# Constants in one array by partition, and small steps placed in the gaps of the first layernorm

## The chip, the cores and the metric

The kernel runs on all eight cores of one Trainium2 chip. The cores don't talk to each other. The metric is the device time of the slowest core, in microseconds (us). A core has five engines, each with an instruction queue of its own: TensorE (PE, with its weight loads as PEld), VectorE (DVE), ScalarE (ACT), GpSimd (POOL) and SyncE (SP, which only issues transfers here). Engines wait for each other by semaphores.

## What is computed

Two gated layers over `x` (2 x 1024 x 2048). The first is a product of the quantised layernorm of x with the quantised context; the second is a product with a weight matrix that is looked up from bit planes. Cut to what matters:

```python
def fake_quant(x, s, z):
    q = clip(round(x / s + z), 0, 255)
    return (q - z) * s

n = layernorm(x)
x = x + tanh(g_xattn) * (fake_quant(n, s1, z1) @ fake_quant(ctx, s2, z2))
n = layernorm(x)
idx = sum(bit p of qweight << p for p in range(4))      # one code of 4 bits for each weight
w = take_along_axis(lut4, idx, axis=1)                  # (2048 out, 2048 in)
x = x + tanh(g_ffn) * (n @ w.T + bias)
```

(The reference also has a second table with eight bits for rows whose norm is over a threshold; the rows here are normalised and lie under it, and the kernel computes the four-bit case.)

## The kernel before

Each core takes 512 rows of x (four tiles of 128, `t` = 0 to 3) and half of the output columns of the second layer. `xs` holds the four x tiles of 128 x 2048.

**First layer.** VectorE takes the statistics of a tile (`x_stats`, L764 and L766) and then, in `normal_q1`, makes scale and shift of the quantisation from mean and variance: a chain of 128x1 steps, each of which waits for the one before by a semaphore of VectorE's own (`after(step(...))`), with one square root that ScalarE makes (`root`, L410). Tiles 0 and 1 have a chain each, tiles 2 and 3 share the third. The results are `lq`; I call them lq(0), lq(1) and lq(2, 3). Then ScalarE writes the quantised rows (`scale`, L436; tile 3 is done by GpSimd in two halves, L362 and L364), TensorE transposes them (`q1_fill`, L878, two fills of 8 blocks for a tile), and ScalarE copies them out of PSUM (`q1_copy`, L442). The context is 2048 x 2048. It is taken in four chunks of 512 columns, c = 0 to 3, and each chunk in four pieces of 512 rows (j), 1 MB each: `load_ctx` issues a transfer, `ctx_scale` (L465, on ScalarE) quantises the piece, and `x1_piece(c, j, tiles)` (L983) multiplies it with the tiles of a pair: p0 is tiles 0 and 1, p1 is tiles 2 and 3. `row_sums` (L886), `r_high`, `r_subtract` (L892) and `r_low` make a correction for the zero points, which the last piece of each chunk adds (L981). `x1_add(c, t)` (L791, on VectorE) adds a finished block of 128 x 512 to xs.

**Weights.** The second layer's weights are made in 16 units. For each, GpSimd (and ScalarE for some) computes eight leaves (`leaf`, L343 and L423), each a line of two table entries over bit 0 of the codes; VectorE then selects among them by the other three bits: one mask (L708) and seven selects (L729). Bit 0 of four units is made at once by `bit0(g)`, eight steps on VectorE (L695). TensorE transposes a finished unit (`w_fill`, L907); ScalarE (`w_high`, `w_low`) and TensorE (`w_subtract`, L914) split it into two halves of 16 bits. The selects are a generator, `selects`, and `some(k)` does the next k steps of it between VectorE's other work (a mask or a select each).

**Second layer.** `mean_n` and `normal_n` make the second layernorm on VectorE from sums and from squares (ScalarE), GpSimd scales the rows (`n_rows`, L377), TensorE and ScalarE transpose and split them (`n_fill` L932, `n_subtract`, `n_high`, `n_low`), and `ffn_pair` and `ffn` (L995 to L997, L1015 to L1017) multiply. The results leave through `y_scale` and `out_add`.

**The order is written out by hand.** Each engine's queue is the order of the calls in its block. Transfers all go through SyncE's queue in this order: the six scalars (L282), the table (L283), the first bit planes (L286), x tiles 0 and 1, context piece 0, x tiles 2 and 3, the other three context pieces, the bias (L301), then planes and context in turn. The lines around the change, of VectorE:

```python
            selects = units()
            bit0(0)
            tanh_used()
            x_stats(0)
            normal_q1(1, slice(0, 1))
            x_stats(1)
            normal_q1(2, slice(1, 2))
            some(1)
            x_stats(2)
            x_stats(3)
            normal_q1(3, slice(2, 4))
            some(12)
            x1_chunk(0)
```

`tanh_used` is three steps: TFN (128x1, L680), ro (128x8, L681) and ALPHA (128x1, two inputs in SBUF, L683). `zero_points` on GpSimd waits for ALPHA.

Of the kernel before, what the change touches and what calls it, by code (L numbers as in the profile page):

```python
# [25 lines left out]
P = 128  # L26
# [57 lines left out]
def act_leaves(n):  # L84

    return (0, 3) if n >= 9 else (0,) if n == 0 else ()
# [25 lines left out]
def build(nc, x, ctx, par6, qplanes, lut4, bias, out):  # L112
    es = ExitStack()
    with es:
# [11 lines left out]
        q_v = qplanes.rearrange("(t p) b w -> p t (b w)", p=P)  # L126
# [27 lines left out]
        par = sb("par", [P, 6], F32)  # L154
# [29 lines left out]
        lut = sb("lut", [P, OT, LEVELS], F32)  # L184
# [3 lines left out]
        bia = sb("bia", [P, OT], F32)  # L188
# [13 lines left out]
        par_in, lut_in, bias_in = sem("par_in"), sem("lut_in"), sem("bias_in")  # L202
# [78 lines left out]
        def _(sp):  # L281
            sp.dma_start(par[:, :], par6.partition_broadcast(P)).then_inc(par_in, 16)  # L282
            sp.dma_start(lut[:, :, :], lut4.rearrange("(t p) v -> p t v", p=P)).then_inc(lut_in, 16)  # L283

            def load_planes(g):
                sp.dma_start(qw[:, g % 2].rearrange("p t b w -> p t (b w)"), q_v[:, 2 * g:2 * g + 2]).then_inc(qw_in[g % 2], 16)  # L286
# [14 lines left out]
            sp.dma_start(bia[:, :], bias.rearrange("(t p) -> p t", p=P), allow_slow_non_contiguous=True).then_inc(bias_in, 16)  # L301
# [103 lines left out]
        def _(act):  # L405
# [133 lines left out]
            ctx_scale(0, 2)  # L539
            r_high()  # L540
            ctx_scale(0, 3)
# [51 lines left out]
            act.wait_ge(bias_in, 16)  # L593
# [25 lines left out]
        def _(dve):  # L619
# [20 lines left out]
            dve.wait_ge(par_in, 16)  # L640
# [20 lines left out]
            dve.wait_ge(lut_in, 16)  # L661
# [23 lines left out]
            def bit0(g):  # L685
# [82 lines left out]
            def root_of(n, t, between=lambda: None):  # L768

                between()  # L770
                dve.wait_ge(root_ready, n)
                after(step(V.reciprocal(lnp[:, INV, t], ln[:, ROOT, t])))
                after(step(V.tensor_tensor(ln[:, HALF, t], ln[:, NEG_VAR, t], lnp[:, INV, t], ALU.mult)))
                after(step(V.tensor_tensor(lnp[:, ERR, t], ln[:, HALF, t], lnp[:, INV, t], ALU.mult)))
                after(step(V.tensor_scalar(ln[:, GAIN, t], lnp[:, ERR, t], 0.5, 1.5, ALU.mult, ALU.add)))
                after(step(V.tensor_tensor(lnp[:, RSTD, t], ln[:, GAIN, t], lnp[:, INV, t], ALU.mult)))

            def normal_q1(n, t, between=lambda: None):
# [55 lines left out]
            some(12)  # L834
# [3 lines left out]
            dve.wait_ge(bias_in, 16)  # L838
# [27 lines left out]
        def _(pe):  # L866
# [262 lines left out]
def declare_and_build(nc):  # L1129
# [5 lines left out]
    par6 = given("par6", (6,))  # L1135
    planes = given("planes", (COLS, 4, WORDS), I32)
    lut4 = given("lut4", (COLS, LEVELS))
    bias = given("bias", (COLS,))
    out = nc.dram_tensor("out", (COLS, TOK), F32, kind="ExternalOutput").ap()
    build(nc, x, ctx, par6, planes, lut4, bias, out)  # L1140
# [34 lines left out]
```

## Time and profile before

| | us |
|---|---|
| median of three runs (230.43 to 233.87) | 232.07 |
| the profiled execution | 232.1 |
| its span, first to last instruction, on the slowest core (5) | 230.1 |
| spans of the eight cores | 226.8 to 230.1 |
| TensorE busy, of the span | 195.2 |
| VectorE busy | 201.6 |
| GpSimd busy | 162.1 |
| ScalarE busy | 137.3 |

All times below count from the first instruction of the span, on core 5 unless another is named. An instruction's row has its start, its duration, engine, line, operation, the tiles out<-in with their shape, and how many were merged; where the engine had been idle, the idle time before it and what ended it follow in brackets. Merged rows show the time from the first start to the last end. The two idle ends of a kernel like this one are its beginning, where everything waits for loads, and its end; in the middle one asks which engine waits least. DMA share is that of the core's 16 transfer engines.

### The profile page before, as it was taken

How to read it: one execution, taken by the hardware profiler on the slowest of the kernel's cores; microseconds unless marked ns; L12 is line 12 of the kernel's file. 1: busy time of each engine (PE TensorE's matmuls, PEld its weight loads, DVE VectorE, ACT ScalarE, POOL GpSimd, SP SyncE). 2: the span in 40 equal slices, each digit the busy share in tenths (PEclk: the TensorE clock that was granted, in tenths of full speed). 3: DMA queues.
4: the chain of work that ended last, by engine and by line, in shares of the span. 5: the costliest groups of instructions: out<-in, count | busy, mean ns of one | idle time of the engine just before them, and what ended most of it. 6: DMA issues, size and time to landing. Idle time of an engine off the chain costs nothing.

```text
span 230.1 us, 3205 instructions; the slowest of 8 cores (226.8 to 230.1 us)
## 1 busy us (share of the span) xinstructions
PE 195.2 (85%) x1122; PEld 112.7 (49%) x1122; DVE 201.6 (88%) x314; ACT 137.3 (60%) x136; POOL 162.1 (70%) x149
## 2 busy tenths in 40 slices
PE   0004979999999999987997599999999999599994
PEld 0003546454444545655894489745554545145441
DVE  3998899689998999969889999999999999797921
ACT  8438696997886935776338558453627422537230
POOL 8593099946766884699599997993979777684000
PEclk9999999999999999997999999999999999799999
DMA  4999989899999200000000101010010100000011
GB/s 70 320 336 328 340 264 286 253 249 306 336 346 290 87 4 0 3 0 3 0 3 0 45 0 48 0 46 4 0 46 0 48 0 0 12 35 29 20 46 46
DMA packets 13507, 24.45 MB, mean 106 GB/s; under 512 B 2736, under 2 KB 3760, under 8 KB 12976
## 3 DMA queue, kind: packets, MB, share of 16 engines
q1 hardware_dynamic: 13488, 24.19, 33.4%
q8 instruction: 13, 0.21, 0.4%
q14 instruction: 6, 0.05, 0.1%
HBM read 22.09 MB, written 2.10 MB: 105 GB/s over the span
## 4 chain that ended last, share of the span: by engine, by line
PE 39%; DVE 28%; POOL 13%; issue 11%; DMA 3%; ACT 3%; SPq 1%; DVEq 0%; POOLq 0%; ACTq 0%
PE acc L983 23%; DVE leaf L729 18%; POOL leaf L343 11%; DVE st L764 4%; DMA xs<-x 3%; PE acc L1015 3%; PE acc L1017 3%; PE acc L1016 3%; PE tp L907 3%; DVE mk L708 2%; POOL q_area L377 2%; PE tp L914 1%; PE acc L981 1%; ACT leaf L423 1%; ACT area L465 1%
## 5 line engine op out<-in xcount | busy, mean ns | idle before, releaser
L343 POOL TENSOR_SCALAR leaf<-b,lutd,lut 128x1024 f32<-128x1024 uint8 x113 | 133.9, 1195 | 27.9 <-DVE leaf L729 24.7
L729 DVE COPY_PREDICATED leaf<-mk,leaf 128x1024 f32<-128x1024 uint8 (+2 forms) x120 | 143.2, 1236 | 5.7 <-ACT leaf L423 2.8
L983 PE MATMUL acc<-area,q_area 128*128 128x512 f16 x256 | 61.9, 387 | 0.6 <-ACT area L465 0.5
L983 PEld LDWEIGHTS acc<-area,q_area 128*128 128x128 f16 x256 | 25.2, 99 | 29.9 <-issue 1.7
L465 ACT ACTIVATE area<-area,par,der 128x2048 uint8<-128x2048 f32 x16 | 33.2, 2090 | 3.5 <-DMA area<-ctx 3.5
L481 ACT ACTIVATE area<-tp 128x1024 f16<-128x1024 f32 (+2 forms) x10 | 8.5, 853 | 34.0 <-PE tp L907 34.0
L1015 PE MATMUL acc<-area 128*128 128x512 f16 x64 | 25.0, 390 | 2.7 <-ACT q_area L503 2.7
L1016 PE MATMUL acc<-area 128*128 128x512 f16 x64 | 24.8, 387 | 0.0
L1017 PE MATMUL acc<-area 128*128 128x512 f16 x64 | 24.8, 387 | 0.0
L423 ACT ACTIVATE leaf<-b,lut,lutd 128x1024 f32<-128x1024 uint8 x15 | 17.8, 1231 | 2.8 <-DVE b L695 2.8
L995 PE MATMUL acc<-area,wT_lower 128*128 128x256 f16 x64 | 18.2, 285 | 1.2 <-ACT area L515 1.2
L878 PE MATMUL acc<-ident,area 128*128 128x128 f16 x32 | 3.1, 266 | 18.1 <-ACT area L436 18.1
L996 PE MATMUL acc<-area,wT_lower 128*128 128x256 f16 x64 | 18.3, 286 | 0.0
L997 PE MATMUL acc<-area,wT_lower 128*128 128x256 f16 x64 | 18.2, 285 | 0.0
L907 PE MATMUL tp<-ident,leaf 128*128 128x128 f32 x128 | 16.9, 273 | 1.2 <-DVE leaf L729 1.2
L791 DVE SCALAR_TENSOR_TENSOR xs<-acc,der,xs 128x512 f32<-128x512 f32 x16 | 11.8, 749 | 6.5 <-PE acc L983 6.5
L907 PEld LDWEIGHTS tp<-ident,leaf 128*128 128x128 f32 x128 | 15.0, 141 | 4.4 <-DVE leaf L729 1.6
L708 DVE TENSOR_TENSOR mk<-qw,mk 128x768 int32<-128x768 int32 x16 | 15.4, 960 | 0.4
L377 POOL TENSOR_SCALAR q_area<-xs,lnx 128x1024 f32<-128x1024 f32 x8 | 9.5, 1196 | 6.9 <-DVE lnx L821 4.6
L1017 PE MATMUL acc<-area,wT_lower 128*128 128x512 f16 x32 | 12.1, 379 | 0.0
L1016 PE MATMUL acc<-area,wT_lower 128*128 128x512 f16 x32 | 12.1, 379 | 0.0
L1015 PE MATMUL acc<-area,wT_lower 128*128 128x512 f16 x32 | 12.1, 379 | 0.0
(119 smaller groups left out, 255.6 us busy)
## 6 DMA issues: line engine op xcount, KB each, us to landing
area<-ctx SPq DMA_DIRECT2D x16, 1024.0 KB, 10.4
xs<-x SPq DMA_DIRECT2D x4, 1024.0 KB, 13.1
out<-q_area SPq DMA_DIRECT2D x8, 256.0 KB, 2.2
qw<-planes SPq DMA_DIRECT2D x4, 256.0 KB, 6.1
lut<-lut SPq DMA_DIRECT2D x1, 64.0 KB, 3.7
par<-par SPq DMA_DIRECT2D x1, 3.0 KB, 3.0
bia<-bias SPq DMA_DIRECT2D x1, 4.0 KB, 14.5
```

The costliest lines, as they stand in the source:

```text
L343: G.tensor_scalar(leaf[:, i] if i else first_leaf(n), b0_bytes(n), lutd[:, n // 2, i:i + 1], lut[:, n // 2, 2 * i:2 * i + 1], ALU.mult, AL ...
L423: A.activation(first_leaf(n) if i == 0 else leaf[:, i], b0_bytes(n), ACT.Identity, bias=lut[:, n // 2, 2 * i:2 * i + 1], scale=lutd[:, n / ...
L465: A.activation(q2_bytes[:, c % 2, j * KP:(j + 1) * KP, :, 0], ctx_st[:, j], ACT.Relu, bias=par[:, Z2:Z2 + 1], scale=der[:, RS2:RS2 + 1]).t ...
L708: V.tensor_tensor(mk_words[:, :, :, :], words, bits, ALU.bitwise_and).then_inc(masks_made, 1)
L729: V.copy_predicated(L[dst][:, part], mk_bytes[:, bit - 1, part], L[src][:, part]).then_inc(selected, 1)
L907: last = T.matmul(w_banks(v)[:, i], first_leaf(n)[:, k * P:(k + 1) * P], ident32[:, :], start=i == 0, stop=True, is_transpose=True, skip_g ...
L983: last = T.matmul(bank(c, t), q1T[:, t, k], q2[:, c % 2, k], start=k == 0, stop=k == KT - 1)
L995: T.matmul(acc[:, o, m], w[:, 0], nT[:, k, 0, m], start=k == 0, stop=False)
L996: T.matmul(acc[:, o, m], w[:, 0], nT[:, k, 1, m], start=False, stop=False)
L1015: T.matmul(dst, w[:, 0], nT[:, k, 0], start=k == 0, stop=False)
L1016: T.matmul(dst, w[:, 0], nT[:, k, 1], start=False, stop=False)
L1017: last = T.matmul(dst, w[:, 1], nT[:, k, 0], start=False, stop=k == KT - 1)
```

## The change

**Loads.** The host hands over the table, the six scalars and the bias as one array of 128 x 142, a row for each partition (the scalars repeated), and the bit planes by partition too. One transfer replaces three; the waits `par_in`, `lut_in` and `bias_in` become one, `const_in`.

**VectorE.** `bit0(0)` no longer runs ahead of the first statistics: its eight steps are drawn one at a time in the gaps of the first chain, after `shift`, after each of the five steps of `root_of`, after MEAN_R, the rest at the end. The three tanh steps go into the gaps of the second chain in the same way. The single select step after the second chain moves behind the third (`some(1)`, `some(12)` become `some(13)`). Later, one step moves between `x1_add(3, 2)` and `x1_add(3, 3)`.

**GpSimd and ScalarE.** Leaf 0 of unit 0 moves from ScalarE to GpSimd. ScalarE's order up to chunk 0 is new, and so is TensorE's.

```diff
 def act_leaves(n):
-    return (0, 3) if n >= 9 else (0,) if n == 0 else ()
+    return (0, 3) if n >= 9 else ()
...
+        const = sb("const", [P, OT * LEVELS + 6 + OT], F32)
+        lut = const[:, 0:OT * LEVELS].rearrange("p (t v) -> p t v", v=LEVELS)
+        par = const[:, OT * LEVELS:OT * LEVELS + 6]
+        bia = const[:, OT * LEVELS + 6:]
...
-            sp.dma_start(par[:, :], par6.partition_broadcast(P)).then_inc(par_in, 16)
-            sp.dma_start(lut[:, :, :], lut4.rearrange("(t p) v -> p t v", p=P)).then_inc(lut_in, 16)
+            sp.dma_start(const[:, :], consts).then_inc(const_in, 16)
...
-            sp.dma_start(bia[:, :], bias.rearrange("(t p) -> p t", p=P), allow_slow_non_contiguous=True).then_inc(bias_in, 16)
...
             top_slot(0)
-            act.wait_ge(par_in, 16)
+            act.wait_ge(const_in, 16)
             A.activation(der[:, TX:TX + 2], par[:, 4:6], ACT.Tanh).then_inc(tanh_ready, 1)
             top_slot(1)
-            act.wait_ge(lut_ready, 1)
-            leaves(0)
             root(1, slice(0, 1))
             scale(0)
             root(2, slice(1, 2))
...
             scale(1)
             ctx_scale(0, 0)
             q1_copy(2)
+            q1_copy(3)
             root(3, slice(2, 4))
-            q1_copy(3)
+            ctx_scale(0, 1)
             scale(2)
-            ctx_scale(0, 1)
+            ctx_scale(0, 2)
             q1_copy(4)
             q1_copy(5)
             q1_copy(6)
             q1_copy(7)
-            ctx_scale(0, 2)
+            ctx_scale(0, 3)
             r_high()
-            ctx_scale(0, 3)
             r_low()
...
-            def tanh_used():
+            def tanh_steps():
                 dve.wait_ge(tanh_ready, 1)
-                after(step(V.tensor_scalar(col(TFN), col(TF), 1.0 / NSCALE, None, ALU.mult)))
+                a = step(V.tensor_scalar(col(TFN), col(TF), 1.0 / NSCALE, None, ALU.mult))
+                yield
+                after(a)
                 a = step(V.tensor_scalar(ro[:, 0], rmax[:, 3], col(TFN), None, ALU.mult))
+                yield
                 after(a)
                 V.tensor_tensor(col(ALPHA), col(SS), col(TX), ALU.mult).then_inc(der_ready, 1)
+                yield
...
-            def root_of(n, t, between=lambda: None):
+            def root_of(n, t, between=lambda: None, aside=lambda: None):
+
+                def chain(inst):
+                    a = step(inst)
+                    aside()
+                    after(a)
 
                 between()
                 dve.wait_ge(root_ready, n)
-                after(step(V.reciprocal(lnp[:, INV, t], ln[:, ROOT, t])))
...
+                chain(V.reciprocal(lnp[:, INV, t], ln[:, ROOT, t]))
+                chain(V.tensor_tensor(ln[:, HALF, t], ln[:, NEG_VAR, t], lnp[:, INV, t], ALU.mult))
+                chain(V.tensor_tensor(lnp[:, ERR, t], ln[:, HALF, t], lnp[:, INV, t], ALU.mult))
+                chain(V.tensor_scalar(ln[:, GAIN, t], lnp[:, ERR, t], 0.5, 1.5, ALU.mult, ALU.add))
+                chain(V.tensor_tensor(lnp[:, RSTD, t], ln[:, GAIN, t], lnp[:, INV, t], ALU.mult))
...
             selects = units()
-            bit0(0)
-            tanh_used()
             x_stats(0)
-            normal_q1(1, slice(0, 1))
+            normal_q1(1, slice(0, 1), bit0_steps(0))
             x_stats(1)
-            normal_q1(2, slice(1, 2))
-            some(1)
+            normal_q1(2, slice(1, 2), tanh_steps())
             x_stats(2)
             x_stats(3)
             normal_q1(3, slice(2, 4))
-            some(12)
+            some(13)
             x1_chunk(0)
...
-            x1_chunk(3, PAIRS[1])
+            x1_add(3, 2)
+            some(1)
+            x1_add(3, 3)
             mean_n(PAIRS[1])
-            some(5)
+            some(4)
             normal_n(5, PAIRS[1], lambda: None)
...
                 q1_fill(n)
             x1_piece(0, 0, p0)
             row_sums(p0)
+            x1_piece(0, 1, p0)
             q1_fill(4)
             q1_fill(5)
             q1_fill(6)
-            x1_piece(0, 1, p0)
+            x1_piece(0, 2, p0)
             q1_fill(7)
-            x1_piece(0, 0, p1)
-            x1_piece(0, 1, p1)
+            x1_piece(0, 0, p1[:1])
+            x1_piece(0, 1, p1[:1])
+            x1_piece(0, 0, p1[1:])
             row_sums(p1)
-            x1_piece(0, 2, p0)
+            x1_piece(0, 1, p1[1:])
             r_subtract()
             x1_piece(0, 2, p1)
             x1_piece(0, 3, p0)
```

## Rows read from the trace of the kernel before

**Rows 1.** TensorE's waits, 32 to 99 us, then 99 us to the end (total, times, longest).
```profile
PE acc L983 <- ACT area L465: 0.5, 1, 0.5
...
PE acc L1015 <- ACT q_area L503: 2.7, 1, 2.7
```
**Rows 2.** The cores: span and mean granted clock of TensorE.
```profile
core 0: 226.8 us, clock 0.999
...
core 5: 230.1 us, clock 0.983
```
**Rows 3.** Busy time of 104 to 112 us: PE, PEld, DVE, ACT, POOL, granted clock.
```profile
104.00:112.00 8.00, 6.77 (x46) 5.21 (x45) 7.35 (x17) 4.23 (x8) 5.42 (x5) 0.79 0.01 2
```
**Rows 4.** Timeline of SyncE's queue: the table's issue.
```profile
1.17 0.42 SPq L283 DMA_DIRECT2D lut<-lut  x1
```
**Rows 5.** Transfers that began in 1.5 to 3.75 us, then in 30 to 33 us.
```profile
DMA packets 1190, 0.09 MB, mean 41 GB/s; under 512 B 1167, under 2 KB 1190, under 8 KB 1190
...
DMA packets 1379, 0.49 MB, mean 163 GB/s; under 512 B 1054, under 2 KB 1232, under 8 KB 1379
```
**Rows 6.** Timeline of VectorE up to lq(2, 3).
```profile
6.87 1.66 DVE L695 SCALAR_TENSOR_TENSOR b<-qw,mk 128x128 int32<-128x128 int32 x8
...
8.89 1.04 DVE L683 TENSOR_TENSOR der<-der 128x1 f32<-128x1 f32 x1
10.20 2.48 DVE L764 BATCH_NORM_STATS2 st<-xs 128x6 f32<-128x512 f32 x4 [0.27 <-DMA xs<-x]
...
13.51 0.17 DVE L772 RECIPROCAL mk<-ln 128x1 f32<-128x1 f32 x1 [0.27 <-ACT ln L410]
...
14.82 0.28 DVE L786 TENSOR_SCALAR lq<-mk,der,par 128x1 f32<-128x1 f32 x1
...
19.63 0.28 DVE L786 TENSOR_SCALAR lq<-mk,der,par 128x1 f32<-128x1 f32 x1
19.82 0.95 DVE L708 TENSOR_TENSOR mk<-qw,mk 128x768 int32<-128x768 int32 x1
...
28.06 0.28 DVE L786 TENSOR_SCALAR lq<-mk,der,par 128x2 f32<-128x2 f32 x1
```
**Rows 7.** Timeline of VectorE: a tensor_scalar from SBUF to SBUF beside a leaf.
```profile
102.95 0.62 DVE L806 TENSOR_SCALAR square_rest<-squares 128x2 f32<-128x2 f32 x1
```
**Rows 8.** Timeline of GpSimd: leaves, and the wait ahead of scale(3).
```profile
8.73 8.25 POOL L343 TENSOR_SCALAR leaf<-b,lutd,lut 128x1024 f32<-128x1024 uint8 x7 [2.46 <-DVE b L695]
...
28.44 1.20 POOL L362 TENSOR_SCALAR unread<-xs,lq 128x1024 int16<-128x1024 f32 x1 [8.80 <-DVE lq L786]
...
98.82 10.60 POOL L343 TENSOR_SCALAR leaf<-b,lutd,lut 128x1024 f32<-128x1024 uint8 x9
```
**Rows 9.** Timeline of ScalarE: two copies, a row scale, a context scale.
```profile
18.42 1.94 ACT L442 ACTIVATE q_area<-acc 128x1024 f16<-128x1024 f16 x2 [0.20 <-PE acc L878]
20.25 2.10 ACT L436 ACTIVATE area<-xs,lq 128x2048 uint8<-128x2048 f32 x1
22.23 2.09 ACT L465 ACTIVATE area<-area,par,der 128x2048 uint8<-128x2048 f32 x1
```
**Rows 10.** Timeline of TensorE in chunk 0, up to w_fill(0).
```profile
22.40 1.89 PE L878 MATMUL tp<-ident,area 128*128 128x128 f16 x16 [3.16 <-ACT area L436]
...
34.86 3.62 PE L983 MATMUL acc<-area,q_area 128*128 128x512 f16 x16
38.31 1.91 PE L886 MATMUL tp<-q_area,ones 128*128 128x256 f16 x16
...
44.09 0.39 PE L981 MATMUL acc<-cz,r_hl 128*128 128x512 f16 x1 [0.20 <-issue]
...
48.41 1.04 PE L907 MATMUL tp<-ident,leaf 128*128 128x128 f32 x8
```
**Rows 11.** Timeline of VectorE: x1_add(0, 0) and x1_add(3, 3).
```profile
45.38 0.75 DVE L791 SCALAR_TENSOR_TENSOR xs<-acc,der,xs 128x512 f32<-128x512 f32 x1 [2.02 <-PE acc L983]
...
101.81 0.75 DVE L791 SCALAR_TENSOR_TENSOR xs<-acc,der,xs 128x512 f32<-128x512 f32 x1 [1.78 <-PE acc L983]
```

More of the change, by code:

```diff
@@ L109, in tick, with build @@
         return self.n
-def build(nc, x, ctx, par6, qplanes, lut4, bias, out):
+def build(nc, x, ctx, consts, qplanes, out):
     es = ExitStack()
@@ L200, in build @@
         mv1 = mk[:, 816:816 + 2 * NT].bitcast(F32).rearrange("p (t m) -> p t m", m=2)
-        par_in, lut_in, bias_in = sem("par_in"), sem("lut_in"), sem("bias_in")
+        const_in = sem("const_in")
         qw_in = [sem(f"qw_in{g}") for g in range(2)]
@@ L281, in _ @@
         def _(sp):
[L282 to L283 removed]
+            sp.dma_start(const[:, :], consts).then_inc(const_in, 16)
             def load_planes(g):
[L286 removed]
+                sp.dma_start(qw[:, g % 2].rearrange("p t b w -> p t (b w)"), qplanes[:, 2 * g:2 * g + 2].rearrange("p t b w -> p t (b w)")).then_inc(qw_in[g % 2], 16)
             def load_ctx(c, j):
@@ L592, in _ @@
             n_low(7)
-            act.wait_ge(bias_in, 16)
+            act.wait_ge(const_in, 16)
             w_high(6)
@@ L638, in _ @@
             after(a)
-            dve.wait_ge(par_in, 16)
+            dve.wait_ge(const_in, 16)
             step(V.reciprocal(col(RS1), par[:, S1:S1 + 1]))
@@ L658, in _ @@
                     step(V.tensor_scalar(der[rows, CZP:CZP + 1], czh[rows, :], 1.0, None, ALU.mult))
-            dve.wait_ge(lut_in, 16)
+            dve.wait_ge(const_in, 16)
             a = step(V.tensor_reduce(rmax[:, 0], lut[:, :, :], AX.X, ALU.max, apply_absolute_value=True))
@@ L699, in bit0 @@
                         i.then_inc(b0_ready, 1)
+                    yield
+            def bit0(g):
+                for _ in bit0_steps(g):
+                    pass
             def unit(n):
@@ L766, in x_stats, with normal_q1 @@
                 step(V.bn_aggr(mv1[:, t], st1[:, t].rearrange("p a n -> p (a n)")))
-            def root_of(n, t, between=lambda: None):
+            def root_of(n, t, between=lambda: None, aside=lambda: None):
[3 more added lines that the diff above has]
+                    after(a)
                 between()
                 dve.wait_ge(root_ready, n)
-                after(step(V.reciprocal(lnp[:, INV, t], ln[:, ROOT, t])))
[L773 to L778, printed above, removed]
+                chain(V.reciprocal(lnp[:, INV, t], ln[:, ROOT, t]))
[3 more added lines that the diff above has]
+                chain(V.tensor_tensor(lnp[:, RSTD, t], ln[:, GAIN, t], lnp[:, INV, t], ALU.mult))
+            def normal_q1(n, t, others=()):
+                others = iter(others)
+                aside = lambda: next(others, None)
                 after(own.n)
@@ L781, in normal_q1 @@
                 V.tensor_scalar(shift[:, t], mv1[:, t, 0], -1.0, None, ALU.mult).then_inc(shift_ready, 1)
+                aside()
                 dve.wait_ge(shift_ready, n)
-                root_of(n, t, between)
+                root_of(n, t, aside=aside)
                 step(V.tensor_scalar(lq[:, 0, t], lnp[:, RSTD, t], col(RS1), None, ALU.mult))
-                after(step(V.tensor_tensor(lnp[:, MEAN_R, t], shift[:, t], lnp[:, RSTD, t], ALU.mult)))
+                a = step(V.tensor_tensor(lnp[:, MEAN_R, t], shift[:, t], lnp[:, RSTD, t], ALU.mult))
+                aside()
+                after(a)
                 V.tensor_scalar(lq[:, 1, t], lnp[:, MEAN_R, t], col(RS1), par[:, Z1:Z1 + 1], ALU.mult, ALU.add).then_inc(ln_ready, 1)
+                for _ in others:
+                    pass
             def x1_add(c, t):
@@ L837, in _ @@
             x1_chunk(1, PAIRS[0])
-            dve.wait_ge(bias_in, 16)
+            dve.wait_ge(const_in, 16)
             step(V.tensor_scalar(ro[:, 1], bia[:, :], col(TF), None, ALU.mult))
@@ L1134, in declare_and_build @@
     ctx = given("ctx", (D, D))
[L1135 to L1138, printed above, removed]
+    consts = given("consts", (P, OT * LEVELS + 6 + OT))
+    planes = given("planes", (P, OT, 4, WORDS), I32)
     out = nc.dram_tensor("out", (COLS, TOK), F32, kind="ExternalOutput").ap()
-    build(nc, x, ctx, par6, planes, lut4, bias, out)
+    build(nc, x, ctx, consts, planes, out)
 def kernel(x, ctx_4096, g_xattn, g_ffn, L0_xattn_x1_scale, L0_xattn_x1_zp, L0_xattn_x2_scale, L0_xattn_x2_zp,
@@ L1159, in own_first, with by_partition @@
             return np.roll(a, -h * (a.shape[axis] // 2), axis)
+        def by_partition(a):
+            return np.ascontiguousarray(a.reshape(OT, P, *a.shape[1:]).swapaxes(0, 1))
         mine = slice(h * COLS, (h + 1) * COLS)
@@ L1164 @@
             "ctx": np.ascontiguousarray(own_first(own_first(ctx[b], 0), 1)),
-            "planes": np.ascontiguousarray(own_first(planes[:4, mine].transpose(1, 0, 2), 2)),
-            "lut4": np.ascontiguousarray(lut4[mine]),
-            "bias": np.ascontiguousarray(bias[mine]),
-            "par6": par6,
+            "planes": by_partition(own_first(planes[:4, mine].transpose(1, 0, 2), 2)),
+            "consts": np.concatenate([by_partition(lut4[mine]).reshape(P, -1), np.broadcast_to(par6, (P, 6)),
+                                      by_partition(bias[mine])], axis=1),
         })
```

6 lines of the change are left out of this document (1 added, 5 removed).

## Prediction

> **What bounds the kernel now.** I read the waits of TensorE first. From 32 to 99 us it waits 0.5 us for anything another engine makes [rows 1]: once the first context chunk is flowing, TensorE works without a break to the end of the attention product. After 99 us what it waits for longest is ScalarE, 2.7 us in one wait [rows 1], and ScalarE there empties what TensorE has made: the two hold each other. VectorE's selects run beside them and have to wait too, 1.78 us before x1_add(3, 3), for TensorE [rows 11]. So the end moves with the moment at which TensorE's unbroken run starts, provided that VectorE follows. I mark that moment by w_fill(0), at 48.41 us [rows 10].
>
> Next, the cores. Core 0 takes 226.8 us at clock 0.999, core 5 takes 230.1 at 0.983 [rows 2]. Core 5's granted clock falls to 0.79 between 104 and 112 us, right after TensorE's waits in the LN2 hand-over [rows 3]. The measured time is that of the slowest core, so it contains this loss. The change touches nothing between those waits, so I leave it in.
>
> Last, the front. The chain is: first x tile lands, then VectorE's LN1 statistics and short root chains, then ScalarE's scale, then TensorE. I count from X, the start of the first statistics: 10.20 us, 0.27 us after VectorE had run out of work [rows 6]. On this clock lq(0) is ready at X+4.90, lq(1) at X+9.71 (one mask of 0.95 follows, ahead of the next statistics), lq(2, 3) at X+18.14, w_fill(0) at X+38.21 [rows 6, 10].
>
> **The loads.** The table, in 64-byte pieces, and the six scalars fill 1.5 to 3.75 us with 1190 packets that carry 0.09 MB at 41 GB/s, with planes and x behind them in the same queue [rows 5]. One array by partition is 128 packets. No row shows a packet of that size; the bounds for X are one issue slot, 0.4 (the table's own is 0.42) [rows 4], and, at the other end, that slot plus nearly the whole 2.25 us stretch, about 2.4. The table is issued second, at 1.17 [rows 4], and I give its packets two thirds of the stretch, 1.5 us: 0.4 + 1.5 = 1.9, X = 8.3. VectorE's own preparation (lutd) ends before bit 0 starts at 6.87 [rows 6], so it does not take over as the limit. The 1024 four-byte packets of the bias, most of the 1054 small ones at 30 to 33 us [rows 5], go too. They are worth nothing directly: TensorE waits for no context piece after 32.5 us [rows 1]; without that cover a late piece would have cost up to 2 us, as long as they took.
>
> **Bit 0 into LN1's first chain.** It costs 1.66 us for eight steps, 0.207 each, and was done at 6.87 to 8.5 us while x was on its way [rows 6]: it was nearly free, and now sits on the chain. A chain step follows the last after 0.2 us (13.51 to 14.82 us is seven issues), of which some 0.07 is issue. With a bit-0 step between, the pitch is 0.07 + 0.207 = 0.28. The step before the root wait is covered by that wait; six others cost 0.07 to 0.08 each, the eighth 0.2. So lq(0) is ready at X+5.35, bit 0 at X+5.55, and the second statistics start at X+5.45, 0.63 late.
>
> **POOL's eight leaves.** ScalarE's leaf goes to POOL. POOL starts 0.2 us after bit 0 (8.73 before) [rows 8], now X+5.75, and takes 1.18 us a leaf: eight end at X+15.2, zero_points (1.5) and leaf (1, 0) at X+17.9. Scale(3) needs lq(2, 3) at X+19.5 below, and POOL stood idle 8.80 us before it [rows 8], so 1.6 us of room stay and I cost it at nothing. Without that room q1_fill(6) is late next.
>
> **The tanh steps into the second chain.** Here the order costs most. ALPHA, a 128x1 product with both inputs in SBUF, took 1.04 us instead of about 0.15: it started at 8.89, inside POOL's first leaf of 8.73 to 9.93, and ended with it [rows 6, 8]. A 128x2 tensor_scalar from SBUF to SBUF took 0.62 us at 102.95, also up to the end of a running leaf (98.82 plus four times 1.18 is 103.54) [rows 7, 8]. In the new order POOL makes leaves back to back from X+5.75, with ends at X+9.31 and X+10.49. The ro step is due at X+8.83 (second statistics plus the 3.31 from 10.20 to 13.51, plus 0.07). If it waits like the row of 102.95, it ends at 9.31; the HALF step follows, then ALPHA, which meets the next leaf and waits until 10.49 instead of 9.1. Together 1.4 us. If ro does not wait, ALPHA finds the end at 9.31 and the loss is 0.2. TFN, one element, I cost at nothing; were it held too, at most 1.18 more. I take 1.4, since ro's form is nearest to the row of 102.95. So lq(1) is at X+11.75, not X+10.35.
>
> The Trainium skill's page "SBUF — State Buffer", section "Who interferes with whom", has a rule against this placement: a VectorE instruction with two SBUF inputs, or one in a two-port mode, which tensor_scalar can enter, and a GpSimd instruction that reads SBUF exclude each other for a whole instruction. By it both steps wait and the sum is the 1.4 above; reading the ALPHA row alone, the sum would be 1.2 less. The trace agrees for ALPHA, with its 1.04.
>
> **Rest of VectorE's front.** lq(1) is 2.04 later than before, and the mask (0.95) leaves: lq(2, 3) would be ready at X+18.14 + 2.04 - 0.95 = X+19.2. But root(3) now stands behind q1_copy(3) on ScalarE, which gets there at X+17.63, 0.3 after the variance: X+19.5. Behind it in ScalarE's queue are all context scales.
>
> **ScalarE and TensorE, new order.** ScalarE's scales follow each other at 1.98 us, copies at about 0.95 [rows 9]. Scale(1) starts at X+11.85, ctx_scale(0, 0) 13.83, copies 2 and 3 15.82 and 16.73, root(3) 17.63, ctx_scale(0, 1) 17.75, scale(2) 19.75 (lq is there), ctx_scale(0, 2) 21.75, copies 4 to 7 from 23.75. TensorE: fills 2 and 3 at X+13.95, 16 transposes in 1.89 at the half pace which they had before after an idle 3.16 us, then x1_piece(0, 0, p0), which I let run at the same half pace: eight products in the 3.45 us that 16 take at full pace (34.86 to 38.31) [rows 10], to X+19.4. From there full pace: row_sums (256 columns) 1.73, piece 1 1.73, fills 4 to 6 0.47 each (eight transposes at twice the pace of 22.40), piece 2 1.73, to X+26.0. All inputs are ready in time: piece 2 needs ctx_scale(0, 2) at X+23.85, fill 7 copy 5 at X+25.7. Fill 7 ends at X+26.5. From its end to w_fill(0) it was 48.41 - 34.86 = 13.55 us [rows 10]; piece 2 of p0 (1.73) is already done and the old 0.20 of waiting at 44.09 goes: 11.62. So w_fill(0) starts at X+38.1 = 46.4.
>
> **Later edits.** With some(13) and lq(2, 3) at 27.8, VectorE reaches the first x1_add at about 43.8; it stood idle 2.02 us there [rows 11], so the mask fits, and TensorE's fourth sum is done just before 46.4: VectorE follows. One select between x1_add(3, 2) and x1_add(3, 3) fills 1.3 of the 1.78 us of waiting [rows 11]. This helps VectorE alone; TensorE sets the end on the slow cores, so I count nothing.
>
> **Sum.** X gives 1.9, the new order behind X 0.1: 48.41 - 46.4 = 2.0 us. The profiled execution took 232.1 us (span 230.1 and 2.0 around it), which is also the median of the three runs, 232.07. 232.1 - 2.0 = 230.1.
>
> **Rivals.**
> 1. The stall does not come (ro runs beside the leaves). Scale(1) starts at X+10.65, behind copy 1, and all after it is 1.2 earlier: 228.9. For it: only one tensor_scalar row shows a wait. Against it: that row's form.
> 2. X hardly moves, 0.4: small packets cost little, and the first long reads start when they start. Gain 0.5: 231.6. For it: no row shows x's own start without the table ahead of it. Against it: 1190 packets stand ahead of it in one queue [rows 5].
> 3. No core loses clock. The slowest core is then like core 0: 226.8 less 2.0, and 2.0 around it: 226.8. For it: core 0 does not lose any. Against it: the waits before the fall stay.
> 4. Slower: TensorE's pace in chunk 0 does not rise where I let it. Its half pace would then hold for row_sums, piece 1, the fills and piece 2, 6.6 us of work counted twice: 2.0 - 6.6, so 236.7. It decides against the change from 2.0 us of such work. For it: the idle stretch ahead of fill 2 grows from 3.2 to 4.4 us, since lq(1) is later. Against it: in the old order, with the same instructions in front, the long row at 34.86 is at full pace.
>
> **Chances.** Forecast 0.48 (its own range, X from 0.4 to 2.4 earlier, 229.6 to 231.6); no stall 0.22; X unmoved 0.12; no clock loss 0.10; slower 0.08. Leaving out the last two at the ends, the range is 227.4 (no stall and X at its best is 228.4, less 1.0 for the median of few runs, which spread over 230.43 to 233.87) to 232.2. 2% is about what a measurement can tell from no change: faster means under 227.4, which takes rival 3 and a little of rival 1, 0.13; slower means over 236.7, rival 4 at its worst, 0.03; the same 0.84.
>
> **What would show it.** First statistics at about 8.3 us; nothing but the landing ahead of them. In the second chain, ALPHA and ro each ending with a leaf, lq(1) 11.75 after X. ScalarE without a gap from scale(1) to copy 7. POOL idle ahead of scale(3) for less than 2 us. TensorE at full pace in row_sums, w_fill(0) at 46.4, and the same 2.0 us earlier at x1_add(3, 3) and at the end. I am wrong if w_fill(0) comes early and the end does not, for then VectorE or ScalarE, not TensorE's start, holds the end; or if X stays near 10.

## The result and the profile after

The changed kernel takes 232.60 us (median of 20 runs) where the kernel before takes 231.81 in the same comparison: a ratio of 1.0046, 95% interval 1.0026 to 1.0066. By the ratio it became slower by 1.07 us; the forecast was 2.0 us faster, and 232.6 lies outside the range. (Intervals that are wide below come from runs in which the chip was disturbed for part of the time and few were left to compare; those runs are read by their profiles.)

The profiled execution of the changed kernel took 232.97 us. The cores, span and mean granted clock:

```profile
core 0: 226.7 us, clock 0.991
...
core 3: 229.8 us, clock 0.991
core 4: 227.8 us, clock 1.000
core 5: 225.7 us, clock 1.000
core 6: 230.8 us, clock 0.984
```

Against [rows 2] something is new: cores 4 and 5 both keep the full clock and end 2.1 us apart. Before, the cores at full clock ended within 0.4 us of each other (226.8 to 227.2). The clock is therefore not what differs. What does is seen on VectorE, first on core 6, the slowest (start, length, instruction, idle time ahead of it and what ended it):

```profile
6.23 0.23 DVE L672 TENSOR_TENSOR lutd<-const 128x64 f32<-128x64 f32 x1
11.92 2.47 DVE L769 BATCH_NORM_STATS2 st<-xs 128x6 f32<-128x512 f32 x4 [5.46 <-DMA xs<-x]
...
16.93 0.27 DVE L802 TENSOR_SCALAR lq<-mk,der,const 128x1 f32<-128x1 f32 x1
...
17.32 2.47 DVE L769 BATCH_NORM_STATS2 st<-xs 128x6 f32<-128x512 f32 x4
...
20.70 0.47 DVE L679 TENSOR_SCALAR ro<-rmax,der 128x8 f32<-128x8 f32 x1
...
21.20 1.12 DVE L682 TENSOR_TENSOR der<-der 128x1 f32<-128x1 f32 x1
...
23.15 0.28 DVE L802 TENSOR_SCALAR lq<-mk,der,const 128x1 f32<-128x1 f32 x1
...
29.55 0.17 DVE L782 RECIPROCAL mk<-ln 128x2 f32<-128x2 f32 x1 [0.55 <-ACT ln L408]
...
30.87 0.28 DVE L802 TENSOR_SCALAR lq<-mk,der,const 128x2 f32<-128x2 f32 x1
...
102.74 0.75 DVE L809 SCALAR_TENSOR_TENSOR xs<-acc,der,xs 128x512 f32<-128x512 f32 x1 [0.52 <-PE acc L1000]
```

and the first statistics of core 0:

```profile
9.26 2.47 DVE L769 BATCH_NORM_STATS2 st<-xs 128x6 f32<-128x512 f32 x4 [3.25 <-DMA xs<-x]
```

VectorE has its constants ready at 6.46 us and then waits for x tile 0, 5.46 us on core 6 and 3.25 on core 0. Over the eight cores the first statistics (X) start at 9.26, 9.38, 9.72 and 9.87 on four, and at 11.82, 11.92, 11.99 and 12.45 on the other four. Before, all eight lay between 9.87 and 10.32. So half the cores gained some 0.5 us, half lost some 2.0, and the time is that of the slowest.

The late cores are 1, 3, 4 and 6: one of each pair 0 and 1, 2 and 3, 4 and 5, 6 and 7. Which core of a pair it is changes from run to run (over the 20 runs the mean span of each core is between 227.7 and 228.4 us), but it is always one. Take 1.5 us off the span of a core whose clock was about 0.991 and 3.1 at 0.983, which is what these levels cost the kernel before: then the earlier core of a pair ends at 224.6 to 226.6 us and the other at 227.2 to 229.0, in all 80 pairs of the 20 runs.

The transfers show where it arises. DMA issues of core 3 (late), for planes(0) and x tile 0: count, size, us from issue to landing:

```profile
qw<-planes SPq DMA_DIRECT2D x1, 256.0 KB, 7.3
...
xs<-x SPq DMA_DIRECT2D x1, 1024.0 KB, 10.8
```

and of core 0 (early):

```profile
qw<-planes SPq DMA_DIRECT2D x1, 256.0 KB, 5.4
...
xs<-x SPq DMA_DIRECT2D x1, 1024.0 KB, 7.6
```

It is the 256 KB of planes, ahead of the x tile in the same queue, that land late. In the new layout the words of a partition lie together, 8 KB of them, and a load takes 2 KB from each partition: 128 rows of 2 KB, 8 KB apart. In the old layout the same load was one block of 256 KB, in rows of 1 KB. The planes land later than before on every core: 4.7 to 5.5 us after issue on the four early cores and 6.6 to 7.3 on the four late ones, against 3.5 to 5.1 before, although fewer packets stand ahead of them. Only on the late cores does the x tile follow. Each transfer is spread over 16 DMA engines; their 16 landings, worked out from the trace's records (us, sorted), are far apart on core 3, and x tile 0, queued behind them, lands later still:

```
planes(0)  3.44 4.87 5.06 5.24 5.32 5.65 5.74 5.87 6.02 6.23 6.96 7.22 7.48 7.84 8.27 8.44
x tile 0   8.60 8.89 8.93 9.17 9.19 9.24 9.54 9.69 9.78 10.04 10.86 11.40 11.45 11.46 12.02 12.42
```

Behind X the changed kernel is faster. On the two cores that kept the clock throughout (4 and 5), the end comes 215.8 us after X; before it was 216.6 to 217.3 on the four such cores (core 0: 226.8 - 10.18). GpSimd, ScalarE, TensorE of core 6, and the window of the clock's fall (columns as in [rows 3]):

```profile
17.60 9.43 POOL L341 TENSOR_SCALAR leaf<-b,lutd,const 128x1024 f32<-128x1024 uint8 x8 [11.25 <-DVE b L695]
...
31.25 1.20 POOL L360 TENSOR_SCALAR unread<-xs,lq 128x1024 int16<-128x1024 f32 x1 [1.56 <-DVE lq L802]
```

```profile
23.46 2.10 ACT L434 ACTIVATE area<-xs,lq 128x2048 uint8<-128x2048 f32 x1 [0.99 <-DVE lq L802]
...
38.01 1.03 ACT L440 ACTIVATE q_area<-tp 128x1024 f16<-128x1024 f16 x1
```

```profile
25.61 1.89 PE L895 MATMUL tp<-ident,area 128*128 128x128 f16 x16 [4.26 <-ACT area L434]
27.59 2.45 PE L1000 MATMUL acc<-area,q_area 128*128 128x512 f16 x8
29.88 1.91 PE L903 MATMUL tp<-q_area,ones 128*128 128x256 f16 x16
...
35.46 1.90 PE L1000 MATMUL acc<-area,q_area 128*128 128x512 f16 x8 [0.47 <-ACT area L463]
...
49.35 1.04 PE L924 MATMUL tp<-ident,leaf 128*128 128x128 f32 x8
```

```profile
104.00:112.00 8.00, 6.09 (x38) 4.50 (x38) 7.42 (x13) 4.23 (x9) 6.35 (x6) 0.79 0.01 2
```

w_fill(0) starts at 49.35, 0.94 us later than in [rows 10]; counted from X it is X+37.43 instead of X+38.21, 0.8 earlier.

### The profile page after: what moved, and what is told of

Its sections match the earlier page's. It is cut to its first block, busy times and chain, and to the rows that moved or that the text cites. A ratio compares the mean times of both kernels' runs of the same rounds, so it can differ in the third digit from the quotient of the medians.

```text
span 230.8 us, 3203 instructions; the slowest of 8 cores (225.7 to 230.8 us)
## 1 busy us (share of the span) xinstructions
PE 193.9 (84%) x1122; PEld 112.4 (49%) x1122; DVE 202.0 (87%) x314; ACT 135.9 (59%) x135; POOL 163.5 (71%) x150
## 4 chain that ended last, share of the span: by engine, by line
PE 66%; POOL 11%; ACT 6%; DVE 6%; issue 5%; DMA 4%; SPq 0%; POOLq 0%; DVEq 0%; ACTq 0%
PE acc L1000 22%; PE acc L1032 9%; POOL leaf L341 9%; PE acc L1034 9%; PE acc L1033 9%; PE tp L924 5%; DMA xs<-x 4%; PE tp L931 3%; ACT area L463 3%; DVE st L769 2%; POOL q_area L375 2%; PE acc L1014 2%; PE acc L1012 2%; PE acc L965 2%; PE acc L1013 2%
## 5 line engine op out<-in xcount | busy, mean ns | idle before, releaser
L341 POOL TENSOR_SCALAR leaf<-b,lutd,const 128x1024 f32<-128x1024 uint8 x114 | 135.1, 1195 | 34.3 <-DVE leaf L734 22.2
L1000 PE MATMUL acc<-area,q_area 128*128 128x512 f16 x256 | 60.9, 382 | 0.6 <-ACT area L463 0.5
L463 ACT ACTIVATE area<-area,const,der 128x2048 uint8<-128x2048 f32 x16 | 33.1, 2090 | 3.3 <-DMA area<-ctx 3.2
L895 PE MATMUL acc<-ident,area 128*128 128x128 f16 x32 | 3.1, 266 | 19.5 <-ACT area L434 19.5
L421 ACT ACTIVATE leaf<-b,const,lutd 128x1024 f32<-128x1024 uint8 x14 | 16.5, 1230 | 0.0
L769 DVE BATCH_NORM_STATS2 st<-xs 128x6 f32<-128x512 f32 x16 | 9.8, 678 | 5.5 <-DMA xs<-x 5.5
L895 PEld LDWEIGHTS acc<-ident,area 128*128 128x128 f16 x32 | 2.6, 122 | 19.9 <-ACT area L434 19.9
L474 ACT ACTIVATE unread<-xs,shift 128x1536 uint8<-128x1536 f32 (+1 forms) x8 | 9.2, 1147 | 5.2 <-issue 3.5
```

The source lines that it names most:

```text
L341: G.tensor_scalar(leaf[:, i] if i else first_leaf(n), b0_bytes(n), lutd[:, n // 2, i:i + 1], lut[:, n // 2, 2 * i:2 * i + 1], ALU.mult, AL ...
L421: A.activation(first_leaf(n) if i == 0 else leaf[:, i], b0_bytes(n), ACT.Identity, bias=lut[:, n // 2, 2 * i:2 * i + 1], scale=lutd[:, n / ...
L463: A.activation(q2_bytes[:, c % 2, j * KP:(j + 1) * KP, :, 0], ctx_st[:, j], ACT.Relu, bias=par[:, Z2:Z2 + 1], scale=der[:, RS2:RS2 + 1]).t ...
L1000: last = T.matmul(bank(c, t), q1T[:, t, k], q2[:, c % 2, k], start=k == 0, stop=k == KT - 1)
```

## The experiments

Theory A: the loads hold x tile 0 back on some cores (A1: the planes' new layout, A2: the small rows of constants ahead), and the order saves time. Theory B: the steps put into the gaps cost the time. Two measures are used beside the ratio: X on the eight cores of the profiled execution, and the mean span of the cores whose clock was 0.996 or more, over the runs of a kernel that were compared (before 226.9 us with a standard deviation of 0.45, the changed kernel 226.7 with 1.3).

**1. Only the planes back in their old order.**

```diff
-    planes = given("planes", (P, OT, 4, WORDS), I32)
+    planes = given("planes", (COLS, 4, WORDS), I32)
-    ... qplanes[:, 2 * g:2 * g + 2].rearrange("p t b w -> p t (b w)")
+    ... q_v[:, 2 * g:2 * g + 2]
```

> The changed kernel with only the weight words (planes) kept in the reference's row order; the merged constants and every engine's new order stay. Theory A1 (the planes' new layout is read unevenly, and x tile 0, queued behind it, lands late on some cores): the first L769 starts between 9.2 and 10.3 us on all eight cores, the cores at full clock differ by under 1 us, and with the 0.8 us that the new order saves the ratio to before is 0.993 to 0.997. Theory A2 (the small constant rows ahead of the planes are the cause): the first L769 still spreads from 9.3 to 12.4 us and the ratio stays at 1.004. Theory B (the loads are innocent, the steps in the gaps cost the time): L769 may move, the ratio stays at 1.00 or above.

Measured: X 8.97 to 10.21 on all cores, full-clock cores 225.2 us (deviation 0.4), 229.82 us, ratio 0.9931 [0.9905, 0.9957]. Core 3, first statistics, then its DMA issues:

```profile
9.20 2.47 DVE L770 BATCH_NORM_STATS2 st<-xs 128x6 f32<-128x512 f32 x4 [3.19 <-DMA xs<-x]
```

```profile
qw<-planes SPq DMA_DIRECT2D x1, 256.0 KB, 2.7
...
xs<-x SPq DMA_DIRECT2D x1, 1024.0 KB, 7.5
```

Planes land after 2.7 us instead of 7.3, x tile 0 after 7.5 instead of 10.8. A1 holds: this one array turns the change from 1.07 us slower into 1.6 us faster. A2 and B fall.

**2. Only the order, loads as before.** The diff is the change without its edits to const, planes and the host part.

> Only the new order of the engines, with all loads as in the kernel before (six parameters, table and bias apart, planes by row). Theory A (either form): the first L769 starts at 9.9 to 10.3 us as before, what follows takes 0.8 us less, ratio 0.995 to 0.998 (about 231.0 against 231.8). Theory B (the steps in the gaps cost the time): ratio 1.003 or above, with the first L769 as before.

Measured: X 9.84 to 10.42, full-clock cores 226.0 us against 226.9, 231.19 us, ratio 0.9977 [0.9951, 1.0002]. The mean of the spans says 0.9 us, as theory A has it; the ratio, 0.5 us, is short of certain by itself. B falls again.

**3. Only the loads, order as before.** The diff is the change's edits to const, planes and the host part.

> Only the new loads (one array of constants, planes by partition), with the order of the engines as before. Theory A (either form): the first L769 starts at 9.3 to 10 us on some cores and 11.8 to 12.5 on others, and without the 0.8 us of the new order the ratio is 1.006 to 1.010. Theory B: the loads save what was forecast (first L769 at 8.3 to 9), ratio 0.991 to 0.995.

Measured: X 9.48 to 10.27 on four cores and 11.53 to 12.10 on the four others (1, 3, 4 and 6 again), 233.39 us, ratio 1.0068 [1.0042, 1.0093]. Core 3:

```profile
12.10 2.47 DVE L762 BATCH_NORM_STATS2 st<-xs 128x6 f32<-128x512 f32 x4 [0.72 <-DMA xs<-x]
```

The loads alone make the kernel slower; the order takes part of it back.

**4. x tile 0 ahead of planes(0).**

```diff
-            load_planes(0)
             for t in range(NT):
                 sp.dma_start(xs[:, t], x_v[t]).then_inc(x_in[t], 16)
+                if t == 0:
+                    load_planes(0)
```

> The changed kernel with x tile 0 issued ahead of planes(0), nothing else changed. Theory A1: nothing uneven is ahead of x tile 0 in the queues, so the first L769 starts at 7 to 9 us on all cores and the ratio falls to 0.985 to 0.992; planes(0) land at 9 to 11, in time for the gaps of the first chain. Theory A2: x tile 0 itself still meets the stall behind the constants, first L769 at 9 to 11.5 with 2 us between cores, ratio 0.995 to 1.002. Theory B: L769 is early and the ratio still 1.00 or above.

Measured: X 7.72 to 9.15, 230.04 us, ratio 0.9939 [0.9913, 0.9965]. X is early on every core, as A1 says, but the time stays behind the forecast of 0.985 to 0.992. Core 3:

```profile
8.46 2.47 DVE L770 BATCH_NORM_STATS2 st<-xs 128x6 f32<-128x512 f32 x4 [2.01 <-DMA xs<-x]
15.49 2.47 DVE L770 BATCH_NORM_STATS2 st<-xs 128x6 f32<-128x512 f32 x4 [1.54 <-DMA xs<-x]
```

The lateness has moved to x tile 1, which now stands behind the planes: the second statistics wait 1.54 us for it here, and 0.89 to 1.37 on cores 0, 5 and 6. On the other four they do not wait: again one core of each pair is late.

**5. Planes by group, then by partition** (2-KB rows, without gaps between them).

```diff
-    planes = given("planes", (P, OT, 4, WORDS), I32)
+    planes = given("planes", (BATCHES, P, 2, 4, WORDS), I32)
-    ... qplanes[:, 2 * g:2 * g + 2].rearrange("p t b w -> p t (b w)")
+    ... qplanes[g].rearrange("p t b w -> p (t b w)")
```

> The changed kernel with the weight words laid out by group of two tiles, then by partition: each load of planes reads one unbroken block of 256 KB, in rows of 2 KB a partition as in the changed kernel (there those rows lie 8 KB apart, over 1 MB). Theory P (the 8-KB pitch is what makes the rows straggle): the first L769 at 9.0 to 10.3 us on all cores, ratio to before 0.990 to 0.996, as with the old row order. Theory Q (the 2-KB rows themselves, 128 in place of 256 of 1 KB, are the cause): the first L769 still spreads to 12 us, ratio 1.002 to 1.007.

Measured: X 8.58 to 9.74 on all cores, ratio 0.9848 [0.9744, 0.9953], too wide to weigh the time. Core 3:

```profile
9.74 2.47 DVE L769 BATCH_NORM_STATS2 st<-xs 128x6 f32<-128x512 f32 x4 [3.05 <-DMA xs<-x]
```

```profile
qw<-planes SPq DMA_DIRECT2D x1, 256.0 KB, 3.3
```

Rows of 2 KB are not the cause; theory Q falls.

**6. Rows 8.5 KB apart.**

```diff
-    planes = given("planes", (P, OT, 4, WORDS), I32)
+    planes = given("planes", (P, OT * 4 * WORDS + 128), I32)
```

> The changed kernel with 512 bytes of padding behind each partition's weight words in memory, so that the 2-KB rows lie 8.5 KB apart and no longer at a power of two; the kernel reads the same words. Theory P1 (the power of two matters, rows that meet in the same part of the memory): the first L769 at 9.0 to 10.3 us on all cores, ratio 0.990 to 0.996. Theory P2 (rows spread over 1 MB are slow at the start at any pitch): the first L769 spreads from 9.3 to 12.4 us, ratio 1.002 to 1.007. Theory Q (2-KB rows): as P2.

> The padded rows (8.5 KB apart) once more, to weigh the time, which the first run left open: there the first L769 started at 8.6 to 9.2 us on all eight cores. If the end follows the first statistics, as it did with the old row order (9.0 to 10.2 us, ratio 0.9931), the ratio to before is 0.988 to 0.993 (about 229.5). If the time does not follow (something else is now last), it is 0.995 or above.

Measured: X 8.57 to 9.18 in the first run (its time left open) and 8.64 to 9.61 in the second; 230.18 us, ratio 0.9933 [0.9909, 0.9957], full-clock cores 224.9 us (deviation 0.3). The second run, core 3:

```profile
9.16 2.47 DVE L769 BATCH_NORM_STATS2 st<-xs 128x6 f32<-128x512 f32 x4 [3.14 <-DMA xs<-x]
```

```profile
qw<-planes SPq DMA_DIRECT2D x1, 256.0 KB, 3.8
...
xs<-x SPq DMA_DIRECT2D x1, 1024.0 KB, 7.5
```

Same 2-KB rows, spread over a little more than the same 1 MB, 512 bytes further apart: no core is late. The mean span says 2.0 us, the ratio 1.6, just short of the 0.988 to 0.993 expected.

**7. The array's size alone**: 8 unread rows at its end, the rows read still 8 KB apart.

```diff
-    planes = given("planes", (P, OT, 4, WORDS), I32)
+    planes = given("planes", (P + 8, OT, 4, WORDS), I32)
```

> The changed kernel with 8 unread rows behind the weight words in memory: the array is 1.06 MB as with the padded rows, and the rows read lie 8 KB apart as in the changed kernel. Theory P1 (the pitch is the cause): the first L769 spreads from 9.3 to 12.4 us, at least two cores above 11. Theory Z (the array's size, and with it where the other arrays lie, is the cause): 8.6 to 10 us on all cores.

Measured: X 9.46 to 10.12 on four cores, 11.05 to 12.26 on four; 232.15 us in one run. Core 3:

```profile
11.55 2.47 DVE L769 BATCH_NORM_STATS2 st<-xs 128x6 f32<-128x512 f32 x4 [5.54 <-DMA xs<-x]
```

```profile
qw<-planes SPq DMA_DIRECT2D x1, 256.0 KB, 6.6
...
xs<-x SPq DMA_DIRECT2D x1, 1024.0 KB, 9.9
```

The 8-KB pitch (the distance from row to row) is the cause, not the size of the array. That its being a power of two is what matters, as theory P1 has it, is not shown: only two distances with gaps were tried, 8 and 8.5 KB, and the rows without gaps of experiment 5 lie 2 KB apart, a power of two as well, and are not late.

**8. Old planes, tanh steps ahead of the first statistics.**

```diff
+            for _ in tanh_steps():
+                pass
             x_stats(0)
             normal_q1(1, slice(0, 1), bit0_steps(0))
             x_stats(1)
-            normal_q1(2, slice(1, 2), tanh_steps())
+            normal_q1(2, slice(1, 2))
```

> Weight words in the old row order (as in the first experiment) and the three tanh steps ahead of the first statistics, where VectorE waits for x tile 0 anyway; bit 0 stays in the gaps of the first chain. Theory S (the prediction's stall: two of these steps wait for GpSimd's leaf in the second chain and hold it up, 1.1 to 1.4 us): the second chain is 1.0 to 1.4 us shorter and the time falls by as much against the first experiment, ratio to before 0.986 to 0.990 (about 228.7). Rival N (the second chain has slack, TensorE does not wait for it): the chain is shorter, the time stays within 0.3 us of the first experiment, ratio 0.992 to 0.995.

Measured: lq(2, 3) at X+18.13 to X+18.19 instead of X+19.2, ratio 0.9829 [0.9727, 0.9931], too wide to weigh the time. The same edit on the padded rows:

> Padded rows and the three tanh steps ahead of the first statistics. Theory S (the two leaf waits in the second chain are paid in full): 1.0 to 1.1 us below the run before this one, ratio to before 0.984 to 0.989 (about 228.5). Rival N (the second chain has slack): within 0.3 us of it.

Measured: 228.60 us, ratio 0.9888 [0.9848, 0.9928], full-clock cores 223.95 us against 224.94. VectorE of core 4:

```profile
6.30 0.23 DVE L679 TENSOR_SCALAR ro<-rmax,der 128x8 f32<-128x8 f32 x1
...
6.56 0.16 DVE L682 TENSOR_TENSOR der<-der 128x1 f32<-128x1 f32 x1
...
8.93 2.47 DVE L769 BATCH_NORM_STATS2 st<-xs 128x6 f32<-128x512 f32 x4 [2.21 <-DMA xs<-x]
...
18.93 0.28 DVE L802 TENSOR_SCALAR lq<-mk,der,const 128x1 f32<-128x1 f32 x1
```

With no leaf running, ro takes 0.23 and ALPHA 0.16 us, where they took 0.47 and 1.12. lq(1) is ready at X+10.28 instead of X+11.51. The second chain has no slack: the end moves by 1.0 us.

**9. x tile 0 first, old planes, tanh ahead.**

> As the run before this one, and x tile 0 issued ahead of planes(0). If the time follows the first statistics (first L769 at 7.7 to 8.5 us against 9.0 to 10.2): another 1 us off, ratio 0.980 to 0.986. If instead the four x tiles and the first context piece, 5 MB in one row of transfers, set the pace (in the run with x first the statistics of tiles 1 to 3 waited 0.98, 0.96 and 0.21 us for their tile on the slowest core): the first L769 is early, the later ones wait for their tiles, and the time stays within 0.5 us of the run before this one.

Measured: X 7.80 to 8.70, ratio 0.9833 [0.9731, 0.9934], level with 0.9829. Core 3:

```profile
7.89 2.47 DVE L771 BATCH_NORM_STATS2 st<-xs 128x6 f32<-128x512 f32 x4 [1.26 <-DMA xs<-x]
...
19.09 2.47 DVE L771 BATCH_NORM_STATS2 st<-xs 128x6 f32<-128x512 f32 x4 [0.82 <-DMA xs<-x]
22.39 2.47 DVE L771 BATCH_NORM_STATS2 st<-xs 128x6 f32<-128x512 f32 x4 [0.52 <-DMA xs<-x]
```

The 1 us gained at X is lost again at tiles 2 and 3: lq(2, 3) is ready at 27.6 us on average over the cores, against 27.3 in experiment 8. Next in line is thus the landing of the later x tiles. That the first context piece, queued between x tiles 1 and 2, holds them up is not shown: issuing it behind x tile 3 was not tried.

**10. All small steps ahead of the first statistics, padded rows**, first bit 0 and then tanh, then the other way round.

```diff
+            bit0(0)
+            for _ in tanh_steps():
+                pass
             x_stats(0)
-            normal_q1(1, slice(0, 1), bit0_steps(0))
+            normal_q1(1, slice(0, 1))
             x_stats(1)
-            normal_q1(2, slice(1, 2), tanh_steps())
+            normal_q1(2, slice(1, 2))
```

> Padded rows, and all the small steps (bit 0 and tanh) ahead of the first statistics, so that both chains are bare; with its eight steps of some 0.2 us VectorE is busy until 8.6 us, about when x tile 0 lands. If the bit-0 steps in the gaps cost what they add (second statistics at 5.40 us behind the first against 4.82 without them): another 0.5 us below the run before this one, ratio 0.982 to 0.987. If they are hidden there, as the change means them to be: the same as the run before this one within 0.2 us, or slower where VectorE is not done when the tile lands.

> As the run with all small steps ahead of the first statistics, but the tanh steps before bit 0, so that ALPHA ends before GpSimd's first leaf starts. In that run ALPHA took 1.04 us beside the first leaf and ended at 9.37 us, where the first L769 then started without a wait for its tile. If that product alone held the first statistics back: VectorE is done at 8.5 us, the first L769 waits for its tile again and starts at 8.6 to 9.2 us, lq(2, 3) 17.7 behind it, and the full-clock cores end at 222.9 to 223.8 us (ratio to before 0.982 to 0.987). If the gap steps of bit 0 are free in the end (other engines set the pace behind them): full-clock cores at 223.6 to 224, ratio as with only the tanh steps ahead, 0.9888.

Measured: 228.95 us, ratio 0.9871 [0.9833, 0.9909], and 228.46 us, ratio 0.9867 [0.9836, 0.9898]; full-clock cores 223.83 and 223.75 us. Bit 0 first, core 4:

```profile
6.38 1.66 DVE L695 SCALAR_TENSOR_TENSOR b<-qw,mk 128x128 int32<-128x128 int32 x8
...
8.40 1.04 DVE L682 TENSOR_TENSOR der<-der 128x1 f32<-128x1 f32 x1
9.37 2.46 DVE L769 BATCH_NORM_STATS2 st<-xs 128x6 f32<-128x512 f32 x4
```

tanh first, core 5:

```profile
6.58 0.16 DVE L682 TENSOR_TENSOR der<-der 128x1 f32<-128x1 f32 x1
6.65 1.66 DVE L695 SCALAR_TENSOR_TENSOR b<-qw,mk 128x128 int32<-128x128 int32 x8
9.34 2.47 DVE L769 BATCH_NORM_STATS2 st<-xs 128x6 f32<-128x512 f32 x4 [1.02 <-DMA xs<-x]
...
19.53 2.47 DVE L769 BATCH_NORM_STATS2 st<-xs 128x6 f32<-128x512 f32 x4 [0.49 <-DMA xs<-x]
```

With bit 0 first, ALPHA meets a leaf again, and on five of the eight cores VectorE, not the tile, sets X. The other way round X is the tile's on all eight, yet x tile 2 then keeps VectorE waiting, 0.49 us here and 0.34 to 0.41 on four more cores. Against the tanh steps alone (223.95) both gain 0.1 to 0.2 us, less than the 0.5 forecast for steps that cost what they add; 223.75 lies in both of the last forecast's ranges. Bit 0 in the gaps costs the end 0.2 us at the most as the x tiles land here. These two and the padded version with the tanh steps alone can't be told apart; all three beat both kernels, by 1.1 to 1.3% against the kernel before.

## Why the prediction was wrong, point by point

**What failed: X = 8.3.** The prediction let the loads move X by 1.9 us for removed table packets, and priced the planes' new layout at nothing without naming it. Both parts were wrong.
- The layout decides the sign. With rows 8 KB apart, planes(0) lands up to 8.44 us and x tile 0 up to 12.42; without that pitch (experiments 1, 5, 6) no core starts its statistics later than 10.21. On one core of each pair it costs about 2.5 us of X (12.05 on average against 9.52 in experiment 1), and the slowest core sets the time.
- The table's term was mis-sized. Between experiments 2 and 1 only the merging of the constants differs: the mean X goes from 10.15 to 9.52, 0.6 us, and the mean span of the full-clock cores from 226.0 to 225.2, 0.8. The 1.9 us (0.4 for the issue slot and 1.5 for the packets) was too much, the lower bound of 0.4 nearer. The lutd step and the bias removal were as forecast: no wait turned up on either.
- The upper end of the range, 232.2, is not worked out from any term: the highest sum inside the forecast and rivals 1 to 3 is 231.6. It left no room for a late planes(0).

The Trainium skill's page "DMA: Bandwidth & Descriptors" (section "Latency and other measured facts", row on HBM row pitch at large powers of two) says that copies between memory tensors whose rows lie at a large power-of-two distance run slower, slightly at 512 KiB and clearly from 2 MiB on, and that at 4 MiB a padding of 4 KiB restores the rate while 192 bytes did not. The runs here resemble it, with 7.3 us against 3.8 for the same 256 KB on core 3, but at 8 KB, far below the distances on that page, and 512 bytes were enough. Whether it is the same effect is not shown. Read as a warning, that row would have been the rival that was missing.

**What held: the end follows X through TensorE's start.** Sum by the forecast's own steps with X as measured on the slowest core: 11.92 instead of 10.20 is 1.7 later, the work behind X 0.8 earlier, so 0.9 later; the two profiled spans differ by 0.7, the ratio says 1.07. With the changed order (the changed kernel, experiments 1, 2, 6 and 7), full-clock cores end X+215.8 to X+216.3, with the order of before (and in experiment 3) X+216.6 to X+217.3.

**Bit 0.** lq(0) X+5.28 (forecast 5.35), second statistics X+5.40 (5.45), and 4.82 without the gap steps: the 0.63 was right as a delay (0.58) and worth at most 0.2 at the end (experiment 10).

**The eight leaves.** They end at X+15.1 (15.2), and GpSimd's wait ahead of scale(3) is 1.56 us (1.6). Nothing was lost there.

**The stall.** ro ended at X+9.25 (9.31), ALPHA at X+10.40 (10.49), lq(1) at X+11.51 (11.75). Taken away, it gives 1.2 us at lq(1), 1.1 at lq(2, 3), 1.0 at the end, against 1.4. Rival 1, no stall, falls. The rule of the Trainium skill's page "SBUF — State Buffer" (section "Who interferes with whom"), that a VectorE instruction with two SBUF inputs or in a two-port mode and a GpSimd instruction reading SBUF shut each other out for a whole instruction, agrees with these rows: ro is 0.24 and ALPHA 0.96 us longer beside a leaf than without one.

**Root(3) and lq(2, 3).** X+19.23 (19.5).

**ScalarE.** No gap from 23.46 to the end of copy 7 at 39.04, as forecast.

**TensorE's pace.** The half pace did not last through x1_piece(0, 0): 2.45 us, not 3.45, and row_sums ran at full pace in 1.91. One wait was not forecast, 0.47 us ahead of piece 2. Together w_fill(0) is at X+37.43 instead of X+38.1. Rival 4 falls: the slower outcome came, by another road.

**x1_add(3, 3).** It waits 0.52 us instead of 1.78 [rows 11], and the end shows no gain of its own. The clock still falls to 0.79 in 104 to 112 us [rows 3], so rival 3 falls.

**Rival 2** is the nearest to the truth on the table's packets, 0.6 for its 0.4, but not on the result, for it had no late cores.

## What to carry to other kernels

When a layout change gives the first load of a queue a new row distance, price its landing as a term of its own, and look at it on every core: a load that lands late can delay what stands behind it in the queue, and the slowest core sets the time. Keep blocks that are read together without gaps, as in experiment 5, or try a padding between the rows; here 512 bytes on 8 KB were enough. Small steps belong where an engine waits for data anyway and no GpSimd pass is running; the gaps of a chain are the worse place when each step can meet such a pass.

## What the hardware showed that was not expected

- The same 2-KB rows, 128 of them from 1 MB: at a distance of 8 KB they landed after 6.6 to 7.3 us on core 3, at 8.5 KB after 3.8 and 4.2 (two runs). Over all cores and profiles it was 4.7 to 7.7 us at 8 KB (where the planes come first), 2.7 to 4.6 at 8.5 KB and 2.7 to 4.4 without gaps. Of the two cores of a pair one is always hit harder, and only there x tile 0 is late. Why the distance matters, and why it hits one core of each pair, was not tried and stays open.
- Fewer and larger packets ahead of x tile 0 were worth 0.6 us where 2.25 us of small ones went away: by the packet records no packet of x started on core 4 between 4.0 and 4.5 us in experiment 1, although planes had landed at 3.85 and the first 12 packets of x, begun at 3.0 to 4.0, took 1.2 to 1.8 us each, against 0.3 for most of them later. What the first reads of x wait for stays open.
